# Graph attention and mixture of experts: scaled attention rows made once a unit, stored and loaded for each head

**Trace summary.** One profiled execution on the slowest core, in us unless ns is written; L12 is line 12 of the kernel. 1 busy time (PEld: TensorE's weight loads), 2 busy tenths in 40 slices (PEclk: granted clock), 3 DMA queues, 4 the chain that ended last, 5 costly groups with the idle time before them and its releaser, 6 DMA issues.

```text
span 1212.2 us, 25980 instructions
## 1 busy us (share of the span) xinstructions
PE 1156.7 (95%) x7702; PEld 1063.6 (88%) x7703; DVE 793.0 (65%) x1682; ACT 577.6 (48%) x1301; POOL 655.0 (54%) x778
## 2 busy tenths in 40 slices
PE   4989999999999989999999999999999999999994
PEld 2978999899899989999998989999898998989873
DVE  6889699988988795209989265443555545555551
ACT  3666677577666677344333343322333333343431
POOL 3776567557464665335444544544555555555553
PEclk8889999999999988999999999999999999999998
DMA  7211121311221342412111375564656656566533
GB/s 226 89 44 42 31 70 47 109 42 45 72 74 42 110 144 72 181 18 27 18 18 18 73 197 118 118 147 71 157 143 151 151 143 159 144 151 151 144 70 61
DMA packets 50465, 117.87 MB, mean 97 GB/s; under 512 B 10768, under 2 KB 11792, under 8 KB 50384
## 3 DMA queue, kind: packets, MB, share of 16 engines
q0 software_dynamic: 18608, 42.74, 19.9%
q1 hardware_dynamic: 31776, 74.10, 18.5%
HBM read 84.97 MB, written 31.85 MB: 96 GB/s over the span
## 4 chain that ended last, share of the span: by engine, by line
PE 77%; DVE 10%; issue 5%; ACT 2%; POOL 2%; DVEq 1%; DMA 1%; ACTq 0%; SPq 0%; POOLq 0%
PE o_ps L1441 13%; PE o_ps L1610 8%; PE o_ps L1612 8%; PE o_ps L1611 8%; PE tr_ps L1426 7%; PE f_ps L1625 5%; PE f_ps L1627 5%; PE f_ps L1626 5%; PE f_ps L1637 2%; PE tr_ps L1597 2%; PE tr_ps L1610 2%; PE tr_ps L1612 2%; PE tr_ps L1611 2%; DVE ring_far L1032 1%; DVE f_ps L1021 1%
## 5 line engine op out<-in xcount | busy, mean ns | idle before, releaser
L1610 PE MATMUL o_ps<-split,xT_hi 128*128 (+1 forms) x696 | 232.2, 334 | 3.1 <-DVE xT_lo L1325 3.1
L1612 PE MATMUL o_ps<-split,xT_lo 128*128 (+1 forms) x696 | 224.6, 323 | 0.0
L1611 PE MATMUL o_ps<-split,xT_hi 128*128 (+1 forms) x696 | 224.5, 323 | 0.0
L652 POOL DMA_INDIRECT out_rows<-t_sb,sidx x71 | 120.5, 1698 | 170.3 <-DVE t_sb L1339 134.4
L1021 DVE SCALAR_TENSOR_TENSOR f_ps<-f_ps,scol,t_sb 128x512 f32<-128x512 f32 x256 | 180.9, 752 | 41.0 <-ACT f_ps L709 28.2
L716 ACT ACTIVATE attention<-tr_ps 128x512 f32<-128x512 f32 x256 | 153.0, 600 | 114.2 <-PE tr_ps L1426 112.7
L1321 DVE TENSOR_TENSOR hid<-sg,o_ps 128x352 f32<-128x352 f32 x71 | 36.9, 520 | 182.2 <-ACT sg L863 180.2
L1441 PEld LDWEIGHTS o_ps<-feat_even,attention 128*128 128x128 f32 x1024 | 132.5, 199 | 11.5 <-issue 8.8
L501 POOL TENSOR_SCALAR attention<-attention,mx 128x512 f32<-128x512 f32 x144 | 106.8, 746 | 65.4 <-DVE mx L1032 63.6
L1441 PEld LDWEIGHTS o_ps<-attention 128*128 128x128 f32 x1024 | 134.5, 200 | 5.2
L1610 PEld LDWEIGHTS o_ps<-split,xT_hi 128*128 128x128 f32 x696 | 130.8, 188 | 6.8 <-issue 6.8
(11 more groups left out here) (257 smaller groups left out, 2448.3 us busy)
## 6 DMA issues: line engine op xcount, KB each, us to landing
w_stage<-in_experts SPq DMA_DIRECT2D x36, 704.0 KB, 5.5
t_sb<-t_rows SPq DMA_DIRECT2D x64, 256.0 KB, 3.2
w_stage<-in_experts SPq DMA_DIRECT2D x18, 768.0 KB, 6.4
x_sb<-in_x SPq DMA_DIRECT2D x4, 1024.0 KB, 7.8
out_rows<-x_sb SPq DMA_DIRECT2D x4, 1024.0 KB, 5.7
xn_rows<-x_sb SPq DMA_DIRECT2D x4, 1024.0 KB, 4.7
out_rows<-t_sb POOLq DMA_DIRECT2D x16, 256.0 KB, 4.0
out_rows<-t_sb,sidx POOLq DMA_INDIRECT x71, 4.9
```

What stands on the lines that cost most here:

```text
L652: nc.gpsimd.indirect_dma_start(out, bass.IndirectOffsetOnAxis(ap=sidx[:, i:i + 1], axis=0), y_sb[:, i, :], None, bounds_check=T + PADS - 1 ...
L1610: nc.tensor.matmul(bank, xT_hi[:, i, k, :], hi, start=(k == 0), stop=False)
L1611: nc.tensor.matmul(bank, xT_hi[:, i, k, :], lo, start=False, stop=False)
L1612: last = nc.tensor.matmul(bank, xT_lo[:, i, k, :], hi, start=False, stop=(k == KC - 1))
```

**Starting point.**

- time, median of 3 runs: 1209.85 us (1209.2 to 1213.21)
- time of the profiled execution: 1213.92 us
- its span: 1212.2 us
- busy, share of the span: PE 95%, DVE 65%, POOL 54%, ACT 48%
- chain that ended last: PE 77%, DVE 10%, issue 5%, ACT 2%, POOL 2%
- slope pass, DVE: 256 instructions, 20.6 to 461.9 us from the start
- copy of the scaled row, ACT: 64 instructions of 0.60 us
- idle of ACT ahead of the exponential, 100 to 500 us: 94.0 us, ended by PE

**Reference program.**

```python
feat = jnp.einsum('nf,hfo->hno', x, W)
attn_self = jnp.einsum('hno,ho->hn', feat, a_self)
attn_neigh = jnp.einsum('hno,ho->hn', feat, a_neigh)
e = attn_self[:, :, None] + attn_neigh[:, None, :]
e = jax.nn.leaky_relu(e, LRELU_ALPHA)              # slope 0.2
e = e + MASK_VAL * (1.0 - adj)[None, :, :]
alpha = jax.nn.softmax(e, axis=-1)
out = jnp.einsum('hnm,hmo->hno', alpha, feat) + b[:, None, :]
```

**Modification.** The scaled row is made for all heads of a unit in one ACT instruction on 16 partitions (`slope_terms`), stored to memory beside the plain rows, and both are loaded for each head. The slope pass reads both operands from SBUF, where it read the scaled one from PSUM. Its result still goes to PSUM. The two loaded rows take the space of two slots of the ring, which has seven.

```diff
-    RING = 9
+    RING = 7
-        t_rows = nc.dram_tensor("t_rows", [2, H, N], f32, kind="Internal").ap()
+        t_rows = nc.dram_tensor("t_rows", [2, 2, H, N], f32, kind="Internal").ap()
-        with nc.sbuf_tensor("ring_far", [P, RING - 5, N], f32) as ring_far:
+        with nc.sbuf_tensor("ring_far", [P, RING - 5 + 2, N], f32) as ring_far:
             pass
+        t_slope = ring_far[:, RING - 5:RING - 3, :]
...
-                sp.dma_start(t_rows[u % 2], st_sb[H:2 * H, :]).then_inc(t_out, 16)
-                sp.wait_ge(t_out, 16 * u + 16)
+                sp.dma_start(t_rows[u % 2, 0], st_sb[H:2 * H, :]).then_inc(t_out, 16)
+                sp.wait_ge(slope_terms_ready, u + 1)
+                sp.dma_start(t_rows[u % 2, 1], st_slope[H:2 * H, :]).then_inc(t_out, 16)
+                sp.wait_ge(t_out, 32 * u + 32)
...
-                sp.dma_start(t_sb[:, q % 2, :], t_rows[u % 2, h, :].partition_broadcast(P)).then_inc(t_in[q % 2], 16)
+                sp.dma_start(t_slope[:, q % 2, :], t_rows[u % 2, 1, h, :].partition_broadcast(P)).then_inc(t_in[q % 2], 16)
+                sp.dma_start(t_sb[:, q % 2, :], t_rows[u % 2, 0, h, :].partition_broadcast(P)).then_inc(t_in[q % 2], 16)
...
-            def slope_row(q):
-
-                act.wait_ge(t_in[q % 2], 16 * (q // 2 + 1))
-                if q >= 1:
-                    act.wait_ge(z_ready, NC * q)
-                nc.scalar.activation(t_ps, t_sb[:, q % 2, :], ACT.Copy, scale=SLOPE).then_inc(slope_ready, 1)
+            def slope_terms(u):
+
+                act.wait_ge(prep_copied, first_step[u] + (1 if UNITS[u][1] == 0 else KC + 1))
+                nc.scalar.activation(st_slope[:], st_sb[:], ACT.Copy, scale=SLOPE).then_inc(slope_terms_ready, 1)
...
                 if c == 0:
-                    dve.wait_ge(slope_ready, q + 1)
+                    dve.wait_ge(t_in[q % 2], 32 * (q // 2 + 1))
                 if r >= 2:
                     dve.wait_ge(e_ready, r - 1)
-                nc.vector.scalar_tensor_tensor(z_ps[:, r % 2, :], t_ps, scol[:, u % 2, c, h:h + 1], t_sb[:, q % 2, :],
+                nc.vector.scalar_tensor_tensor(z_ps[:, r % 2, :], t_slope[:, q % 2, :], scol[:, u % 2, c, h:h + 1], t_sb[:, q % 2, :],
                                                ALU.add, ALU.min).then_inc(z_ready, 1)
```

More of the change, by code:

```diff
@@ L211, in gat_then_experts @@
         sidx = sb("sidx", [P, 2], i32)
+        with nc.sbuf_tensor("st_slope", [2 * H, N], f32) as st_slope:
+            pass
         sg = sb("sg", [P, I])
@@ L239, in gat_then_experts @@
         z_ps = f_ps[:, 0:2, :]
-        t_ps = f_ps[:, 2, :]
         prep_ps = f_ps[:, 3, :]
@@ L313, in gat_then_experts @@
         bias_added = sem("bias_added")
-        slope_ready = sem("slope_ready")
+        slope_terms_ready = sem("slope_terms_ready")
         z_ready = sem("z_ready")
@@ L722, in copy_terms @@
                 if u >= 1:
-                    act.wait_ge(t_out, 16 * u)
+                    act.wait_ge(t_out, 32 * u)
                 nc.scalar.activation(st_sb[:], prep_ps[0:2 * H, :], ACT.Copy).then_inc(prep_copied, 1)
@@ L790, in prepare @@
                     copy_terms(u)
+                    slope_terms(u)
                 if at == TURN_AT:
@@ L817, in _ @@
             copy_terms(0)
+            slope_terms(0)
             copy_columns(0)
@@ L821, in _ @@
             copy_features(0, 1)
-            slope_row(0)
             copy_features(0, 2)
@@ L827, in _ @@
                     exp_step(r)
-                if r == 0:
-                    slope_row(1)
                 u, at = (r - EVAC_LAG) // R + 1, (r - EVAC_LAG) % R
@@ L836, in _ @@
                     copy_normal(g, at)
-                if r % NC == 3 and (r + 5) // NC < TILES // NC:
-                    slope_row((r + 5) // NC)
                 if r == TILES + NC - 1:
```

**Forecast.** Up to about 465 us the attention bounds the kernel, shared by TensorE and VectorE. Some 28 us of GpSimd collisions less 6 us for a shorter slope pass gave 22 us more: 1231 us, range 1204 to 1264.

**After the run.** The edit cost 3.8% of the run time.

The kernel after took 1256.86 us (median of 4 runs, 1254.59 to 1258.01), the kernel before 1210.21 us beside it: 1.0379 times as long, 95% interval 1.0355 to 1.0402, or about 47 us more. The profiled execution took 1254.59 us with a span of 1252.9 us, 40.7 us above the span before. That is less than 47 us because the profiled execution before (1213.92 us) was slower than all the timed runs of its kernel, and the one after was the fastest of its four.

The account below looks back on a forecast made before the run.

Parts of the forecast that it names:

- The mechanism: In the attention, a slope pass with both operands in SBUF and GpSimd's subtraction seem to exclude each other; 256 such collisions.
- The slope pass should shorten: VectorE's slope pass with both operands in SBUF: 662 ns against 752, 23 us off VectorE, about 6 us off the path.
- The cost of a collision: GpSimd's subtraction beside slope passes: up to 256 x 0.44 = 113 us on GpSimd, a quarter, some 28 us, on the path.
- VectorE has to wait too: In the attention, VectorE also has to wait for GpSimd's long additions; no size of its own was given.
- the ring and the second load: A ring of seven evens out less, no size given; a second row load per head is small beside DMA share 0.20.
- the copies taken off ScalarE: 64 copies of 0.60 us leave ScalarE, which mostly waits for TensorE, so they hardly count.
- the two terms: On the attention's path: some 28 us lost to GpSimd collisions, less 6 us from a shorter slope pass.
- the share that lands: The part of a delay that reaches the path: a quarter for the shorter slope pass and a quarter for GpSimd's collisions.

**Why the prediction was right in its direction and wrong in its size.**

The forecast was slower by about 22 us, to 1231 us within 1204 to 1264; it came out slower by about 47, to 1256.86 us. That lies inside the range, but it is more than twice the change that was forecast.

The main cause of the outcome is that VectorE's slope pass (the leaky ReLU of a tile of scores), once both its operands lie in SBUF, and GpSimd's work on the scores exclude each other, so that each waits for the other, and VectorE had too little idle time to hide its waits. Moving that one operand into SBUF alone, with the memory round trip left out, took the kernel to 1260.58 us; putting it alone back into PSUM, with all the rest of the change in place, gave 1212.12 us; putting it back for every second tile gave 1230.36 us. With GpSimd's subtraction of the row extremes moved to ScalarE the median pass was 751 ns again, against 1117. In the kernel with the whole change, no slope pass without a GpSimd instruction beside it took more than 760 ns.

The Trainium skill, page "SBUF — State Buffer", section "SBUF: two separate sides", says that VectorE and GpSimd share one pair of ports under an exclusive lock: a VectorE instruction with two SBUF inputs and a GpSimd instruction that reads SBUF block each other for a whole instruction, whichever starts first. By that rule both sides should lose; the trace agrees: the median slope pass went from 752 to 1117 ns, the median subtraction from 692 ns in both of its groups to 1018 and 1114 ns.

- *The mechanism was seen from a rare case.* The kernel before had 32 passes of VectorE (the one after the exponential of the ELU) with both tensor operands in SBUF, as the change gives to 256. Where GpSimd ran beside one, its subtraction took 1.13 us instead of 0.69; 30 of the 35 subtractions above 0.9 us overlapped such a pass. That step held.
- *"The slope pass should shorten" to 662 ns, 23 us off VectorE and 6 us off the path: this step failed outright.* The shortest pass after the change took 744 ns, as before (743), and with the subtraction taken off GpSimd the median was 751. The 662 ns belong to a pass that writes SBUF and takes a plain number as its scalar; the slope pass writes PSUM and takes a column. Which of the two makes the difference was not separated; the source in PSUM was not it. There was no gain to credit.
- *The cost of a collision, 256 x 0.44 = 113 us on GpSimd, of which a quarter lands: this term was put on one engine alone, and this is the main step that failed.* The subtraction on GpSimd gained 44.9 us of busy time (190.8 to 235.7), not 113, and GpSimd kept idle time (341 busy of 483 us in the attention). In the stretches of 100 us from 200 and 300 us it rose to 70 and 65 us, not to 80 to 89. The prediction said that VectorE has to wait too, but gave that no price. It was the larger part: VectorE gained 74.5 us in the slope pass alone, and it had little slack. Over the attention its busy time went from 393.7 of 440 us to 467.9 of 483; 31 us went into idle time, and 43 us lengthened the attention. The two engines' delays together, 119 us, came close to the 113, but the part on the engine without slack is what reached the time. With every second tile reading PSUM, VectorE's delay was about half (38.5 us) and GpSimd's still 37.4 us, and the time rose by 21 us: it follows VectorE's.
- *That the ring and the second load are small held.* A ring of seven alone took 1210.56 us; with the loads doubled and the operand in PSUM it was 1212.12 us, beside 1209.59 before.
- *That the copies taken off ScalarE hardly count held.* ScalarE lost 23.8 us of busy time, and its idle time ahead of the exponentials, ended by TensorE, grew from 112.7 to 163.8 us.

With the two terms as measured, nothing for a shorter pass and 74 us more on VectorE, the sum still needs the share that lands. VectorE had 46 us of idle time in the attention, so at least 28 us had to lengthen the attention; 43 us did, as only 31 us of the idle time were used. That second number is known only from the trace after the change.

**What to carry to other kernels.**

Before moving an operand of a two-tensor pass on VectorE from PSUM into SBUF, look at what GpSimd does beside it: here the PSUM operand was what let the two run at once, and the copy by ScalarE that put it there (0.60 us a head) was cheap. When a rare instruction in the old trace already has the new form, read both sides of its collisions, price them on both engines, and set against each only the idle time which that engine has in the stretch. That gives the least that must land (here 28 us of 74), and more can (here 43). And compare an instruction of the same destination and scalar before crediting a shorter duration.

**What was not expected of the hardware.**

A wait of TensorE for GpSimd was followed by a lower clock. TensorE stood 2.26 us waiting for GpSimd's subtraction until 233.96 us. That subtraction took 1.12 us, and the addition ahead of it 1.73 us, where their medians before the change were 0.69 and 1.27, so collisions are part of this wait. From 234 to 240 us TensorE's granted clock was 0.50, the lower level of 1.2 GHz, before it was 1.00 again from 241 us. The windows of the kernel after show it (the clock stands behind the five busy times):

```profile
234.00:240.00 6.00, 6.00 (x24) 4.41 (x24) 6.00 (x13) 3.16 (x8) 4.25 (x7) 0.50 0.87 252
241.00:246.00 5.00, 5.00 (x40) 4.06 (x39) 4.56 (x22) 2.51 (x6) 1.13 (x1) 1.00 0.57 101
```

In the first window the four transposes of a tile took 1.06 to 1.12 us, in the second 0.60 to 0.61. Over the span the mean granted clock was 0.969 after and 0.977 before in the profiled executions; the other three runs after had 0.958 to 0.962. What this costs was not measured by itself. An estimate comes from the four runs that moved the operand alone into SBUF: they took from 1258.17 us at a clock of 0.971 to 1263.86 us at 0.958, about 4.4 us for each 0.01. Their median clock is about 0.016 below that of the kernel before on the same chip (0.977 to 0.985), so by that rate some 7 of their 51 us would go with the clock.
